# Softmax sums in rows of their own, and a new order of inverse and statistics in layer 1

**Profiler page.** How to read it: one execution, slowest core, us unless ns; L and a number is a source line. 1 busy time by engine, 2 the same in 40 slices (tenths; PEclk the granted TensorE clock), 3 DMA queues, 4 the chain that set the end, 5 groups by cost and what they waited for, 6 DMA issues and landing times.

```text
span 1259.2 us, 23424 instructions
## 1 busy us (share of the span) xinstructions
PE 1154.3 (92%) x8848; PEld 853.0 (68%) x8864; DVE 899.3 (71%) x1548; ACT 677.0 (54%) x1037; POOL 296.9 (24%) x315
## 2 busy tenths in 40 slices
PE   6889899999999999899999998952999999999996
PEld 5655556656656556566667665541999999999995
DVE  5647987787788688889898987655565555665662
ACT  3344366566575675655655563522556465565561
POOL 6330323424420211421331323123010210210210
PEclk9799899999999999999999999985999999999999
DMA  9113034353341531333243323156737746845810
GB/s 312 42 35 110 26 120 116 113 161 94 100 146 36 160 110 43 114 99 114 87 139 116 96 61 112 35 184 233 264 101 276 263 151 236 290 161 200 309 39 17
DMA packets 84638, 170.59 MB, mean 135 GB/s; under 512 B 9140, under 2 KB 9780, under 8 KB 82625
## 3 DMA queue, kind: packets, MB, share of 16 engines
q1 hardware_dynamic: 80704, 161.15, 39.4%
q0 software_dynamic: 3840, 8.18, 1.8%
HBM read 139.63 MB, written 34.14 MB: 138 GB/s over the span
## 4 chain that ended last, share of the span: by engine, by line
PE 58%; DVE 25%; issue 6%; ACT 5%; DMA 4%; POOL 1%; SPq 0%; DVEq 0%; POOLq 0%; ACTq 0%
PE bank L297 14%; PE bank L298 13%; PE bank L299 13%; DVE negm L1102 9%; PE bank L1672 3%; DVE inv L1162 2%; DVE cT_lo L1181 2%; PE bank L1750 2%; PE bank L1698 2%; DVE xs L1198 2%; PE bank L1702 2%; DMA c_full<-inv_scratch 1%; ACT probs L692 1%; PE bank L1568 1%; PE bank L1580 1%
## 5 line engine op out<-in xcount | busy, mean ns | idle before, releaser
L692 ACT ACTIVATE probs<-bank 128x512 f32<-128x512 f32 x256 | 131.8, 604 | 73.5 <-PE bank L1679 73.5
L1102 DVE TENSOR_REDUCE negm<-bank 128x4 f32<-128x512 f32 x256 | 158.6, 683 | 12.4 <-PE bank L1635 10.8
L297 PE MATMUL bank<-tT_hi,w_hi 128*128 128x256 f32 x512 | 145.7, 285 | 2.0 <-DVE tT_lo L1494 2.0
L299 PE MATMUL bank<-tT_hi,w_lo 128*128 128x256 f32 x512 | 145.7, 285 | 0.0
L298 PE MATMUL bank<-tT_lo,w_hi 128*128 128x256 f32 x512 | 145.7, 284 | 0.0
L1488 DVE TENSOR_TENSOR w_lo<-w_raw,w_hi 128x2048 fp32r<-128x2048 f32 x32 | 73.3, 2290 | 71.6 <-ACT w_hi L949 71.6
L664 POOL DMA_INDIRECT out<-y_sb,tok_id x16 | 41.4, 2590 | 343.4 <-DVE y_sb L1520 341.0
L297 PE MATMUL bank<-xT_hi,wq_hi 128*128 128x512 f32 x256 | 108.1, 422 | 3.2 <-DVE qT_lo L1149 1.4
L949 ACT ACTIVATE w_hi<-w_raw 128x2048 fp32r<-128x2048 f32 x32 | 61.2, 1913 | 87.5 <-PE bank L299 84.3
L297 PE MATMUL bank<-wo_hi,cT_hi 128*128 128x512 f32 x240 | 102.2, 426 | 1.5 <-DVE xs L1198 1.5
L297 PEld LDWEIGHTS bank<-tT_hi,w_hi 128*128 128x128 f32 x512 | 99.0, 193 | 3.5 <-issue 2.3
(11 more groups left out here) (241 smaller groups left out, 2617.4 us busy)
## 6 DMA issues: line engine op xcount, KB each, us to landing
w_raw<-in_w SPq DMA_DIRECT2D x64, 1024.0 KB, 11.3
c_full<-inv_scratch SPq DMA_DIRECT2D x60, 256.0 KB, 4.5
xa<-in_x SPq DMA_DIRECT2D x32, 256.0 KB, 5.6
xb<-in_x SPq DMA_DIRECT2D x32, 256.0 KB, 2.8
x_scratch<-xs SPq DMA_DIRECT2D x32, 256.0 KB, 2.7
xa<-x_scratch SPq DMA_DIRECT2D x32, 256.0 KB, 5.2
xb<-x_scratch SPq DMA_DIRECT2D x32, 256.0 KB, 2.8
out<-xn SPq DMA_DIRECT2D x28, 256.0 KB
```

The source lines that it names most:

```text
L297: nc.tensor.matmul(out, a_hi, b_hi, start=start, stop=False)
L299: return nc.tensor.matmul(out, a_lo, b_hi, start=False, stop=stop)
L692: a.activation(probs[:, g, :], st_bank[g][:, :], ACT.Exp).then_inc(exp_done, 1)
L1102: v.tensor_reduce(negm[:, :, g, m], r_bank(m, g)[:, :].rearrange("p (j k) -> p j k", j=NSUB), AX.X, ALU.max, negate=True).then_inc(max_don ...
```

**Timings so far.**

| what | value |
|---|---|
| time, median of 3 runs (lowest to highest) | 1263.28 us (1258.93 to 1263.33) |
| the profiled execution's own time | 1261.0 us |
| its span in the profile | 1259.2 us |
| mean granted TensorE clock | 0.969 |
| TensorE matmuls busy | 1154.3 us (92%) |
| VectorE busy | 899.3 us (71%) |
| ScalarE busy | 677.0 us (54%) |
| chain that ended last, by engine | TensorE 58%, VectorE 25%, issue 6%, ScalarE 5%, DMA 4% |

**Reference program.**

```python
# both layers, cut to what matters
x = x + xattn(_layernorm(x), ctx)       # layer norm of x: mean, variance, rsqrt
# inside xattn, per head of 32 features:
probs = softmax(scores, axis=-1)        # exp(score - max) / sum over keys
ctx   = einsum('bhts,bhsd->bhtd', probs, vh)
out   = ctx @ Wo.T
```

**Modification.** In every supertile but the last, the sums of each chunk of 128 tokens go to a row of their own: four small matmuls per head with a shifted window of `ones_row` take the place of one over 512 tokens. The bank then holds 128 partitions x 128 tokens, each sum twice. The reciprocal runs over 128 columns in place of 512. All 128 partitions of it are stored, and the loads read rows of 512 tokens from a wider scratch. In layer 1 the store and loads of the inverse are issued ahead of the loads of x in all steps, and the statistics of x (`x_stat`) go from the place behind `tail_shift` to the one behind `c_low`, with `x_shifts` behind `row_max(F, 1)`.

```diff
-    inv_dram = nc.dram_tensor("inv_scratch", [2, HPC, KC * SUP], fp32, kind="Internal").ap()
+    inv_dram = nc.dram_tensor("inv_scratch", [2, HPC, KC, 2 * SUP], fp32, kind="Internal").ap()
...
+        ones_row = sb("ones_row", [KEYS, 2 * HD], fp32)
...
             def inverse_rows(s):
                 sp.wait_ge(inv_done, 2 * (s + 1))
-                load(inv_dram[s % 2, :, :].rearrange("g (m n) -> (g m) n", m=KC), inv[0:P:8, :], inv_store)
+                load(inv_dram[s % 2, :, :, :].rearrange("g m (r n) -> (g m r) n", r=2 * NSUB), inv[:, 0:P], inv_store)
                 sp.wait_ge(inv_store, 16 * (s + 1))
                 wait(sp, o_done, NSUB * s)
                 for g in range(HPC):
-                    load(c_of(s)[0][head(g), :, :].rearrange("p m n -> p (m n)"),
-                         inv_dram[s % 2, g:g + 1, :].to_broadcast([HD, KC * SUP]), invb_load)
+                    load(c_of(s)[0][head(g), :, :],
+                         inv_dram[s % 2, g:g + 1, :, 0:SUP].to_broadcast([HD, KC, SUP]), invb_load)
...
-                inverse_first = real(O) and not (real(TT) and layer(TT) == 1)
-                if inverse_first:
+                if real(O):
                     inverse_rows(O)
...
-                if real(O) and not inverse_first:
-                    inverse_rows(O)
...
+            step(g_.memset(ones_row[:, :], 0.0))
+            g_.memset(ones_row[:, HD:HD + 1], 1.0)
+            g_.memset(ones_row[:, HD + NSUB:HD + NSUB + 1], 1.0)
...
             def inverse(s, h):
-                half = slice(SUP // 2 * h, SUP // 2 * (h + 1))
+                n = SUP if s == LAST else P
+                half = slice(n // 2 * h, n // 2 * (h + 1))
...
-                    if xx and route_tail:
-                        x_stat(X)
                     if fr:
                         q_low(F, 0)
...
                         c_low(O, 2)
                         c_low(O, 3)
                     if xx:
-                        if route_tail:
-                            x_shifts(X)
-                        else:
-                            x_stat(X)
-
+                        x_stat(X)
                     if route_tail:
                         choose(TT)
...
                         row_max(F, 1)
-                    if xx and not route_tail:
+                    if xx:
                         x_shifts(X)
...
-                for g in range(HPC):
-                    mm = t.matmul(sum_bank[head(g), :], ones_sum[:, m, :], probs[:, g, :],
-                                  start=(m == 0), stop=(m == KC - 1), tile_position=(0, HD * g))
+                if s == LAST:
+                    for g in range(HPC):
+                        mm = t.matmul(sum_bank[head(g), :], ones_sum[:, m, :], probs[:, g, :],
+                                      start=(m == 0), stop=(m == KC - 1), tile_position=(0, HD * g))
+                for j in range(NSUB if s < LAST else 0):
+                    first = HD - 2 * NSUB * m - j
+                    for g in range(HPC):
+                        mm = t.matmul(sum_bank[head(g), 0:P], ones_row[:, first:first + HD], probs[:, g, cols128(j)],
+                                      start=(m == 0 and j == 0), stop=(m == KC - 1 and j == NSUB - 1),
+                                      tile_position=(0, HD * g))
                 mm.then_inc(sum_done, 1)
```

More of the change, by code:

```diff
@@ L561, in _ @@
             g_.memset(magic[:, 1:2], -MAGIC)
-            step(g_.memset(ones_sum[:, :, :], 0.0))
+            g_.memset(ones_sum[:, :, :], 0.0)
+            step(g_.memset(ones_row[:, :], 0.0))
+            g_.memset(ones_row[:, HD:HD + 1], 1.0)
+            g_.memset(ones_row[:, HD + NSUB:HD + NSUB + 1], 1.0)
             for m in range(KC):
```

**Outcome.** New time over old: 1.0074, so slower.

The changed kernel takes 1270.47 us (median of 5, 1269.4 to 1277.56) against 1263.28 us (median of 5): a ratio of 1.0074 (of the means), 95% interval 1.0048 to 1.0100, so it is slower. The profiled execution took 1272.77 us with a span of 1271.0 us (before 1261.0 and 1259.2) at a mean granted TensorE clock of 0.960 (before 0.969).

What follows compares the result with a forecast made beforehand. TensorE was taken to bound both layers. Sum: 3 us (sums) + 7.6 (stalls) - 7 (inverse on the chain) - 1 (router step without statistics) = 2.6 us slower, 1265.9 us; likeliest 1265 us, 8 in 10 between 1255 and 1272 us.

Steps and rivals of the forecast that it cites:

- The stall at the router's counts: Four layer 1 steps: statistics of x directly before the choice of experts would stall TensorE about 2.9 us each.
- What the step gains ahead of it: Layer 1 steps with a router tail: shorter inverse and moved statistics would end waits before the router's transposes, about 1 us.
- The net loss of 1.9 us a step, 7.6 us in all: Four layer 1 steps: TensorE stall of about 2.9 us less about 1 us gained, 7.6 us slower together.
- Dearer sum matmuls, 3 us: Softmax sums on TensorE: smaller matmuls would cost 0.05 us more in each of 60 groups, 3 us.
- No gain in layer 0: Layer 0 steps: VectorE time freed by the smaller reciprocal is mostly lost waiting for TensorE, so nothing counted.
- Gains of 7 us where the inverse is on the chain: Change of layers, step without a next x, last but one: 2.3 us each less later waits, 7 us together.
- 1 us in the router step without statistics: Router step without statistics of x: a gain of 1 us was counted.
- The way to the other side: Choice has hidden slack on TensorE, no stall, 1 us per step stays: 1254 us; faster by over 0.5% had 0.24.
- The odds: Whole kernel: chances of faster by over 0.5% 0.24, within 0.5% 0.50, slower by over 0.5% 0.26.

**Why the prediction was right on the stall and wrong on its price.**

The measured outcome, 1270.47 us against 1263.28 (ratio 1.0074, 1.0048 to 1.0100), has one main cause. In four steps of layer 1 the statistics of x, 2.46 us and their aggregation, stand in VectorE's program ahead of the choice of experts, and TensorE stands idle for 2.41 us until the choice lets it count. Behind that stall its granted clock is 0.50, the lower of its two levels (1.2 in place of 2.4 GHz). The four steps together take 197.48 us in place of 182.89 in the profiled executions. With the statistics moved behind the second group of row maxima and all else of the change kept (ScalarE's normalisation moved along), they take 181.43 us and the kernel 1256.88 us.

Point by point:

- **The stall at the router's counts** was forecast as about 2.9 us in four steps, because the statistics stand directly before the choice. Right in place and number of steps; measured 2.41 us.
- **What the step gains ahead of it**, forecast as about 1 us: right, 1.03 us from the maxima's transposes to the first row scores.
- **The net loss of 1.9 us a step, 7.6 us in all: this is the step that failed.** The term was mis-sized: it measured 3.65 us a step, 14.6 us in all. It counted the idle time of TensorE and, without giving a reason, let the work behind it run at the old pace. With ten matmuls put into the stall, whose result nothing reads, the counts still waited for the choice, but the clock stayed at 1.00, and the four steps took 188.45 us. So the clock cost 9.0 us, which was missing from the forecast, and the stall less the gains 5.6 us, 2 us under it. These are profiled executions: the two whose difference is 14.6 us here are 11.8 us apart as a whole, the medians 7.2 us. Even if all the 4.6 us between lay in the four steps, 10 us would be left, more than was forecast; by the medians, filling the stall gave back 6.4 us (1264.09 against 1270.47 us). The Trainium skill says of TensorE in "TensorE: Matmul & The Clock Gate" (Part 1: The HAM clock gate) that "the default state is throttled, and activity releases the throttle"; the trace agrees, with 0.50 behind the stall and 1.00 where TensorE was kept at work; not every such stall brought the clock down, as the last section tells.
- **Dearer sum matmuls, 3 us**: wrong, they cost next to nothing. The term took 0.05 us more in each of 60 groups, and the row that it went by gave no such difference. Along the chain that ended last, a group's 16 small matmuls took 0.87 or 0.88 us against 0.86 to 0.90 for the four large ones, and a layer 0 step stayed at 48.45 us (48.46 before).
- **No gain in layer 0**: right, the freed time became longer waits of VectorE for TensorE, before the row maxima 1.59 us where it was 1.02 and, mostly, before the scaling of the int8 product 2.28 us where it was 0.41. The forecast had named only the first.
- **Gains of 7 us where the inverse is on the chain, and 1 us in the router step without statistics**: the mechanism held, the size was too high. At the change of layers the chain no longer runs through the store and the load of the inverse. The two steps there gave back 1.4 us, the last two steps and the end of the attention 4.5 us, 5.9 of 8 us. In the three kernels that keep the sums and the order of the inverse, and move the statistics or fill the stall, this end gave 2.5 to 3.1 us.
- **The way to the other side**, that the choice has slack on TensorE and the kernel takes 1254 us: it had none where the statistics were put. With the statistics elsewhere the kernel took 1256.88 us, 7.5 us less than the kernel before in the same runs (1264.35), but by another way: a step of layer 1 gained 0.4 us and not 1 us (181.43 against 182.89 us in four).

The time lay within the range of 1255 to 1272 us, but near its upper end, because the clock was not among the terms. That it lay inside owes something to luck: the 3 us for the sums, which did not come, made up for part of the clock. The odds leaned to no difference beyond 0.5%; the median came out 0.57% above that of before, the mean 0.74%.

Why does the freed VectorE time bring so little even in the best order? The four steps fell from 182.89 to only 181.43 us with 2.4 us less of reciprocals in each, because TensorE was busy for about 44.6 of 45.7 us already: there is 1 us of its idle time to win, and several places where 2 us can be lost. That was seen in three more kernels. With the statistics directly behind the choice, TensorE stood 1.92 us for the bank of the counts, and the kernel took 1267.8 us. With the small sums but the old order, the early store of the inverse queued behind the loads of x, TensorE stood 1.5 to 2.1 us before the scores, and the kernel took 1263.32 us. With the new order but the old sums TensorE stood 2.42 to 2.45 us at the counts, the four steps took 199.75 us, and the kernel 1282.45 us.

**What to carry to other kernels.**

Where TensorE is nearly full, moving work on another engine should be priced by the wait that it makes TensorE take: find the next thing in that engine's program that TensorE needs, and put nothing ahead of it that can stand elsewhere. Count a stall of TensorE twice, as idle time and as slow work that can follow behind it; a stretch in which it is fully busy at half the clock looks healthy in the busy share, so read the granted clock beside it. When a result is ready earlier, look at what its transfer will now queue behind.

**What the runs showed of the hardware.**

- Stalls of TensorE of about 2 us brought the granted clock from 1.00 down to 0.50 behind them: 2.41 us in the changed kernel, and with only the small sums and the old order 2.10 us (0.50 from 666 to 670 us) and even 1.52 us (0.99 from 714 to 716 us, then 0.50 to 718 us). It is not certain, though: behind a stall of 1.85 us in that same kernel the clock stayed at 1.00 (616 to 622 us), and so it did behind one of 2.42 us with the new order and the old sums (727 to 734 us). Steps with the same stall thus differ by over a microsecond: in the changed kernel 48.65 and 50.05 us.
- Reciprocals on VectorE go nearly by columns: two of 128x256 took 3.36 us, two of 128x64 took 0.96.
- Splitting a matmul of 512 float32 columns into four of 128, with four column groups side by side, cost TensorE next to nothing: 0.87 or 0.88 us a group along the chain, against 0.86 to 0.90, though it made 32 records of 8.
- A store of 64 KB issued right behind four loads of 256 KB each let the loads that wait for it be issued only after 4.69 us; the same store took a median of 1.5 us to land in the changed kernel, where it goes first.
